# Scales of four row pairs in two halves, wider distances between the steps of the last stage, and projections in blocks of 24 rows with three neighbouring tokens a partition

**Profile.** How to read it: one execution, slowest core, us unless ns; L and a number is a source line. 1 busy time by engine, 2 the same in 40 slices (tenths; PEclk the granted TensorE clock), 3 DMA queues, 4 the chain that set the end, 5 groups by cost and what they waited for, 6 DMA issues and landing times. The chain is left out here.

```text
span 3139.8 us, 76991 instructions
## 1 busy us (share of the span) xinstructions
PE 2777.1 (88%) x17591; PEld 2307.8 (74%) x17591; DVE 2568.4 (82%) x7522; ACT 2089.4 (67%) x4903; POOL 1896.0 (60%) x4090
## 2 busy tenths in 40 slices
PE   6999999999996699999997888888888888888835
PEld 4777777777775699999997777777777777777713
DVE  5999999999995577777776888888898888888952
ACT  5999999999995455555553666666666666666620
POOL 4777777777773000000004888888888888888860
PEclk8999999999998899999999999999999999999957
DMA  4999999999999999999987977777777777777636
GB/s 124 305 318 316 317 315 316 316 316 317 316 317 275 346 356 361 361 358 361 361 330 269 305 228 234 228 233 227 234 227 234 229 232 228 233 227 233 186 126 230
DMA packets 916815, 867.03 MB, mean 276 GB/s; under 512 B 26054, under 2 KB 814028, under 8 KB 904460
## 3 DMA queue, kind: packets, MB, share of 16 engines
q1 hardware_dynamic: 865036, 790.22, 78.8%
q10 hardware_dynamic: 51200, 75.51, 6.4%
q0 software_dynamic: 512, 0.53, 0.1%
HBM read 487.99 MB, written 377.75 MB: 276 GB/s over the span
## 5 line engine op out<-in xcount | busy, mean ns | idle before, releaser
L421 DVE SCALAR_TENSOR_TENSOR stage<-ps_w,mask_T,gates 128x256 f32 (+1 forms) x1152 | 501.9, 479 | 70.1 <-ACT gates L528 55.1
L489 PE MATMUL ps_w<-w_hi,xT_hi 128*128 128x512 f32 x1152 | 506.6, 440 | 0.4 <-DVE xT_lo L408 0.4
L630 DVE TENSOR_TENSOR lo<-raw,hi 128x1152 fp32r<-128x1152 f32 x256 | 336.3, 1355 | 203.7 <-ACT hi L598 118.9
L598 ACT ACTIVATE hi<-raw 128x1152 fp32r (+1 forms) x256 | 304.7, 1241 | 282.1 <-PE ps_p L666 232.0
L301 POOL TENSOR_TENSOR small<-small,minus_half 128x12 f32<-128x12 f32 x196 | 446.5, 2278 | 28.4 <-issue 0.9
L490 PE MATMUL ps_w<-w_lo,xT_hi 128*128 128x512 f32 x1152 | 455.5, 395 | 0.0
L491 PE MATMUL ps_w<-w_hi,xT_lo 128*128 128x512 f32 x1152 | 455.1, 395 | 0.0
L528 ACT ACTIVATE gates<-ps_w 128x256 f32<-128x256 f32 x1152 | 402.8, 381 | 75.5 <-PE ps_w L491 56.8
L662 PE MATMUL ps_p<-hi 128*128 128x384 f32 x1152 | 393.7, 342 | 62.0 <-DVE lo L630 57.7
L793 POOL MEMSET minus_half<- 128x12 f32 x1 | 0.1, 108 | 697.5 <-POOLq L548 697.5
L513 ACT ACTIVATE xn<-xin,small 128x128 f32<-128x128 f32 x960 | 409.0, 490 | 9.8 <-POOL small L456 9.8
(11 more groups left out here) (174 smaller groups left out, 6388.4 us busy)
## 6 DMA issues: line engine op xcount, KB each, us to landing
sides_scratch<-stage SPq DMA_DIRECT2D x144, 1024.0 KB, 7.1
raw<-sides_scratch SPq DMA_DIRECT2D x96, 1536.0 KB, 8.4
xin<-in_x_dram SPq DMA_DIRECT2D x192, 384.0 KB, 4.9
normal_scratch<-xn SPq DMA_DIRECT2D x192, 384.0 KB, 6.7
product_scratch<-prod ACTq DMA_DIRECT2D x128, 576.0 KB, 8.4
prodT<-product_scratch SPq DMA_DIRECT2D x192, 384.0 KB, 4.3
x<-in_x_dram SPq DMA_DIRECT2D x192, 384.0 KB, 4.8
xn<-normal_scratch SPq DMA_DIRECT2D x192, 384.0 KB, 3.8
```

Of the source, the lines that this page charges most:

```text
L421: dve.scalar_tensor_tensor(stage[:, bass.ds(buf, 1), t, :, :, ii // 2, :, ii % 2].rearrange("p b s g c -> p (b s g) c"), ps_w[tile][:, 0:2 ...
L489: pe.matmul(dst[:], hi[:, at], w_hi[:], start=True, stop=False)
```

**Old kernel.**

| what | value |
|---|---|
| median of 3 runs | 3143.87 us (3141.54 to 3146.75) |
| profiled execution, its own time | 3141.93 us |
| profiled execution, span | 3139.8 us |
| PE, DVE busy | 2777.1 us (88%), 2568.4 us (82%) |
| ACT, POOL busy | 2089.4 us (67%), 1896.0 us (60%) |
| DMA | 867.03 MB, 276 GB/s over the span |

**Computes.**

```python
# x: (1, 384, 384, 128); one triangle-multiplication block, then a mixture of experts
a = ln(ln_c(x), ln_g, ln_b)
left  = mask * (a @ Wl + bl) * sigmoid(a @ Wgl + bgl)      # (1, 384, 384, 128)
right = mask * (a @ Wr + br) * sigmoid(a @ Wgr + bgr)
gate  = sigmoid(a @ Wg + bg)
out = einsum('bikc,bjkc->bijc', left, right)               # for each of 128 channels
x = x + (ln(out, cg, cb) @ Wo + bo) * gate
t = x.reshape(1, 384*384, 128)
n = ln_t(t)
logits = n @ gate_w.T + gate_b                             # 64 experts
probs = softmax(logits, axis=tokens)                       # each expert over all tokens
vals, idx = top_k(probs, 8)                                # 8 tokens of each expert
# the chosen tokens pass through their expert (128 -> 512 -> 128, gelu), are weighted
# and are added to t at idx
```

**Patch.** In the third stage the scales are made once for four pairs (`BATCH`), 48 values a partition instead of 12, in two halves: the variances and a first root in the first step of a group of four, a better root in the second. The power operation is replaced by a bit trick and one polynomial step. The products are turned seven pairs ahead instead of two, the new rows are normalised eight pairs behind instead of four, by GpSimd alone in one operation a pair, and the loops end eight steps later. GpSimd also keeps the candidates, which VectorE copied before. The normal rows are read from a different layout. In the first stage blocks have 24 rows, a partition holds three neighbouring tokens (3p, 3p+1, 3p+2), the rows are normalised in place, and a load waits until the normalised rows of its buffer have been stored.

```diff
-IB = 16
+IB = 24
-def steps(eng, step, count, body, lead, first=1):
+def steps(eng, step, count, body, lead, first=1, more=0):
...
-    for n in range((whole - 1) * body, (whole + 1) * body):
+    for n in range((whole - 1) * body, (whole + 1) * body + more):
...
-    xn_d = nc.dram_tensor("normal_scratch", [HALF, P, 2, T, C], F32).ap()
+    xn_d = nc.dram_tensor("normal_scratch", [HALF, 2, N, C], F32).ap()
+    x_threes = x.rearrange("a i (p t) c -> (a i) p t c", t=T)
...
+def first_root(pool, y, v, a):          # each line is followed by pool.drain()
+    pool.tensor_scalar(y.bitcast(U32), v.bitcast(U32), -0.5, float(0x5F1FFFF9), ALU.mult, ALU.add)
+    pool.tensor_tensor(a, y, y, ALU.mult)
+    pool.tensor_tensor(a, a, v, ALU.mult)
+    pool.tensor_scalar(a, a, -0.703952253, 0.703952253 * 2.38924456, ALU.mult, ALU.add)
+    pool.tensor_tensor(y, y, a, ALU.mult)
+def better_root(pool, y, v, a, b):      # a drain between the lines
+    pool.tensor_tensor(a, y, y, ALU.mult)
+    pool.tensor_tensor(a, a, v, ALU.mult)
+    pool.tensor_scalar(b, a, 0.375, -1.25, ALU.mult, ALU.add)
+    pool.tensor_tensor(b, b, a, ALU.mult)
+    pool.tensor_scalar(b, b, 1.0, 1.875, ALU.mult, ALU.add)
+    return pool.tensor_tensor(y, y, b, ALU.mult)
-def half_scale(pool, st, s, minus_half, done):
+def half_variance(pool, st, s):
...
-    pool.tensor_tensor(s[:, 3], s[:, 1], minus_half[:], ALU.pow).then_inc(done, 1)
-    pool.drain()
... (project)
-                after(sp, xT_done, pair * 2 + (2 - U))
-                sp.dma_start(xin[:, 2 * k:2 * k + 2, :].rearrange("p r (t c) -> p (r t) c", t=T),
-                             x_rows[bass.ds(pair * 2, 2)].rearrange("r p t c -> p (r t) c")).then_inc(x_loaded[k], 16)
+                after(sp, xn_kept[k], turn * 16)
+                sp.dma_start(xin[:, 2 * k:2 * k + 2, :],
+                             x_threes[bass.ds(pair * 2, 2)].rearrange("r p t c -> p r (t c)")).then_inc(x_loaded[k], 16)
-            AHEAD = 6
+            AHEAD = PAIRS - 4
...
-                    last = act.activation(xn[:, k, t, :], xin[:, k, t * C:(t + 1) * C], ACT.Identity,
+                    last = act.activation(xin[:, k, t * C:(t + 1) * C], xin[:, k, t * C:(t + 1) * C], ACT.Identity,
... (finish_rows)
-    LOAD, TURN, WEIGH = 6, 2, 1
-    ADD, RECORD, NORM1, TURN1, LOGITS, SEARCH, PLACES, EXPS = 1, 2, 4, 5, 6, 7, 8, 8
+    LOAD, PRODUCT, LOAD_X, TURN, WEIGH = 8, 7, 4, 2, 1
+    ADD, RECORD, NORM1, TURN1, LOGITS, SEARCH, PLACES, EXPS = 1, 2, 8, 10, 11, 12, 13, 14
+    BATCH = 4
+    X1N = 4
...
-                sp.dma_start(xn[:, pair.k % XN].rearrange("p h t c -> p (h t c)"),
-                             xn_d[bass.ds(pair.number(), 1)].rearrange("n p h t c -> p (n h t c)")
+                sp.dma_start(xn[:, pair.k % XN].rearrange("p h t c -> p (h t) c"),
+                             xn_d[bass.ds(pair.number(), 1)].rearrange("n h (t p) c -> p (n h t) c", t=T)
                              ).then_inc(xn_in[pair.k % XN], 16)
... (GpSimd)
+            def x1_normalise(pair):
+                seen = pair + RECORD
+                pool.wait_ge(scales_done, seen.group(BATCH, 3))
+                after(pool, x1T_done, pair.number(2 - 2 * X1N, 2))
+                at = slice(columns(seen, 1, 0).start, columns(seen, 1, 1).stop)
+                pool.tensor_tensor(x1n[:, pair.k % X1N].rearrange("p h t c -> p (h t) c"),
+                                   x1[:, pair.k].rearrange("p h (t c) -> p (h t) c", c=C),
+                                   small[:, slot(seen), 3, at].rearrange("p (n o) -> p n o", o=1)
+                                   .broadcast_to([P, 2 * T, C]), ALU.mult).then_inc(x1n_done, 1)
...
             def step(pair):
                 if (pair - ADD).exists():
                     for h in range(2):
                         residual(pair - ADD, h)
                 if (pair - NORM1).exists():
-                    after(pool, x1T_done, (pair - NORM1).number(-2, 2))
-                    over_std(pool, pair - NORM1, 1).then_inc(x1n_pool, 1)
-                if (pair + TURN).exists() or (pair - RECORD).exists():
-                    scales(pair)
+                    x1_normalise(pair - NORM1)
+                ended = pair - EXPS
+                if ended.exists() and ended.k % GROUP == GROUP - 1:
+                    keep_found(ended)
+                first = pair - pair.k % BATCH
+                if pair.k % BATCH < 2 and ((first - 1 + PRODUCT).exists() or (first - (RECORD + BATCH)).exists()):
+                    (variances, scales)[pair.k % BATCH](pair)
... (TensorE)
-                    for stage, at in ((gate, weigh), (tokens, turn), (product, turn), (tokens1, back)):
+                    for stage, at in ((gate, weigh), (tokens, turn), (product, pair + PRODUCT),
+                                      (tokens1, back)):
... (ScalarE)
-            def x1_normalise(pair):
... (VectorE)
-                    dve.wait_ge(scales_done, pair.number(1))
+                    dve.wait_ge(scales_done, seen.group(BATCH, 3))
...
-                dve.tensor_copy(cand_v[:, bass.ds(g, 1), :].rearrange("p g k -> p (g k)"), top_v[:, slot, :])
...
-                if (pair + TURN).exists():
+                if (pair + PRODUCT).exists():
                     for h in range(2):
-                        product_records(pair + TURN, h)
+                        product_records(pair + PRODUCT, h)
```

More of the change, by code:

```diff
@@ L287, in norm_scale, with then @@
     pool.drain()
-def half_scale(pool, st, s, minus_half, done):
+def first_root(pool, y, v, a):
+    def then():
+        pool.drain()
+    pool.tensor_scalar(y.bitcast(U32), v.bitcast(U32), -0.5, float(0x5F1FFFF9), ALU.mult, ALU.add)
+    then()
+    pool.tensor_tensor(a, y, y, ALU.mult)
+    then()
+    pool.tensor_tensor(a, a, v, ALU.mult)
+    then()
+    pool.tensor_scalar(a, a, -0.703952253, 0.703952253 * 2.38924456, ALU.mult, ALU.add)
+    then()
+    pool.tensor_tensor(y, y, a, ALU.mult)
+    then()
+def better_root(pool, y, v, a, b):
+    def then():
+        pool.drain()
+    pool.tensor_tensor(a, y, y, ALU.mult)
+    then()
+    pool.tensor_tensor(a, a, v, ALU.mult)
+    then()
+    pool.tensor_scalar(b, a, 0.375, -1.25, ALU.mult, ALU.add)
+    then()
+    pool.tensor_tensor(b, b, a, ALU.mult)
+    then()
+    pool.tensor_scalar(b, b, 1.0, 1.875, ALU.mult, ALU.add)
+    then()
+    return pool.tensor_tensor(y, y, b, ALU.mult)
+def half_variance(pool, st, s):
     pool.tensor_tensor(s[:, 1], st[:, :, 1], st[:, :, 4], ALU.subtract)
@@ L340, in _, with load @@
         def _(sp):
-            def load(pair, k):
-                after(sp, xT_done, pair * 2 + (2 - U))
-                sp.dma_start(xin[:, 2 * k:2 * k + 2, :].rearrange("p r (t c) -> p (r t) c", t=T),
-                             x_rows[bass.ds(pair * 2, 2)].rearrange("r p t c -> p (r t) c")).then_inc(x_loaded[k], 16)
+            def load(pair, k, turn):
+                after(sp, xn_kept[k], turn * 16)
+                sp.dma_start(xin[:, 2 * k:2 * k + 2, :],
+                             x_threes[bass.ds(pair * 2, 2)].rearrange("r p t c -> p r (t c)")).then_inc(x_loaded[k], 16)
             PAIRS = IB // 2
-            AHEAD = 6
+            AHEAD = PAIRS - 4
             def store(b, buf, piece):
@@ L359, in keep_normal @@
                 sp.wait_ge(xT_done, pair * 2 + 2)
-                sp.dma_start(xn_d[bass.ds(pair, 1)].rearrange("n p r t c -> p (n r t c)"),
-                             xn[:, 2 * j:2 * j + 2].rearrange("p r t c -> p (r t c)")).then_inc(xn_kept[j], 16)
+                sp.dma_start(xn_d[bass.ds(pair, 1)].rearrange("n r (p t) c -> p (n r) (t c)", t=T),
+                             xin[:, 2 * j:2 * j + 2, :]).then_inc(xn_kept[j], 16)
             def block_of_rows(b, buf):
@@ L373, in _ @@
             for pair in range(AHEAD):
-                load(pair, pair)
+                load(pair, pair, 0)
             for b in range(2):
@@ L507, in normalise @@
                 act.wait_ge(scale_done, row.group(2, 1))
-                after(act, xT_done, row.number(1 - U))
-                after(act, xn_kept[k // 2], row.q * 16)
                 s = small[:, k // 2]
@@ L694, in finish_rows @@
         x1 = sb("x1", [P, U, 2, T * C])
[L695 to L698, removed]
+        st = sb("st3", [P, 2, 2, BATCH, 2, T, 6])
+        small = sb("small3", [P, 2, 4, 2 * BATCH * 2 * T])
+        x1n = sb("x1n", [P, X1N, 2, T, C])
         x1T = [sb(f"x1T{n}", [C, N]) for n in range(4)]
@@ L710, in finish_rows @@
         ps_l = pb("ps3_l", [P, N])
-        loaded = [sem(f"p3_loaded{n}") for n in range(U)]
+        prod_in = [sem(f"p3_prod_in{n}") for n in range(U)]
+        x_in = [sem(f"p3_x_in{n}") for n in range(U)]
         stored = [sem(f"p3_stored{n}") for n in range(U)]
-        half_set = sem("p3_half")
+        kept = sem("p3_kept")
         st_set = sem("p3_st")
@@ L740, in finish_rows, with slot, columns @@
         block = stack.enter_context(nc.Block())
[L742 to L747, removed]
```

(102 more changed lines are left out.)

30 lines of the change are left out of this document (6 added, 24 removed).

**Forecast.** GpSimd was taken to bound the third stage at 6.80 us a pair; 3144 - 134 (192 pairs at 0.7 us saved) + 20 (longer pipeline) + 9 (larger last store) gave about 3039 us, range 2985 to 3095.

**Outcome.** The edit saved 3.4% of the run time.

The changed kernel takes 3039.03 us (median of 4 runs, 3032.43 to 3044.31) against 3145.19 us for the kernel before (also 4 runs): a ratio of 0.9663, with a 95% interval of 0.964 to 0.9686. The profiled execution has a span of 3040.3 us.

What follows compares the result with a forecast made beforehand.

Steps and rivals of the forecast that it cites:

- the pacemaker: Third stage: GpSimd, busy 879 us of the 1000 us window and waiting for no other engine, sets 6.80 us a pair.
- GpSimd's sum: Third stage: GpSimd's time after the change, 1.96 + 1.65 + 1.65 + 0.33 + 0.1, about 5.7 us a pair.
- The width estimate for 48 values: Third stage: a GpSimd operation on 48 values takes 0.29 us, estimated from 0.21 for 12 and 1.00 for 384.
- VectorE's term: Third stage: VectorE's 6.1 us busy a pair, less 0.3 for the copies that leave it, gives 5.8.
- an allowance for coupling: Third stage: three engines at 5.7 to 5.9 us, with GpSimd's scales in bursts, should give about 6.1 us a pair.
- the first stage stays: First stage: no change in time, since TensorE is busy 800 of 800 us and larger transfers bring nothing.
- The larger last block: End of the first stage: a block of 24 rows leaves 3.1 MB more to store, costing 8 to 10 us.
- the longer pipeline: Third stage: the longer pipeline gives back about 20 us at its ends.

**Why the total came out as predicted, and two of its terms did not.**

**The main cause.** GpSimd (POOL) set the pace of the third stage, and the change took enough work from it that VectorE and TensorE now do. The stage went from 1298.3 to 1116.6 us, from 6.80 to 5.85 us a pair of rows (its length over 191 steps). The prediction named GpSimd as the pacemaker because its busy time, drains and issue gaps filled the 1000 us window and it waited for nobody, while VectorE waited 69 us for its power. Two runs show it. With only the power left out of the old kernel, the old short distances kept, the stage took 5.98 us a pair, and VectorE was busy 881 of 900 us. With the power put back in the changed kernel it took 6.12 us, GpSimd was busy 852 of 900 us and waited for no other engine, and the whole rose from 3039.0 to 3106.3 us. The 182 us gained here, less 49 lost in the first stage and 33 in the second stage and the other stretches, are the 99.5 us between the two profiled executions.

**What gave how much.** With the power still in it, the batched kernel was at 6.12 against 6.80 us, and in both GpSimd was full, so its own work tells why. A pair's short operations fell from 1.06 to 0.36 us (one of 48 values takes 0.23 to 0.33 us, in place of four of 12 at about 0.21), the idle time between its instructions from 0.82 to 0.33, and the power from 2.26 to 2.02 (one of 8.03 us in place of four of 2.28). Against that the normalising, all of it now GpSimd's, rose from 0.83 to 1.47 us, and the copies added 0.09. Replacing the power by 11 short operations for four pairs gave the last 0.27 us, and no more, because VectorE and TensorE stand in the way: busy 884 and 881 of 900 us for 155 pairs, 5.7 us each. The wider distances did not show themselves as a source: the old ones carried 5.98 us, with the candidate copies still on VectorE. These took 0.09 us a pair in that run, so 0.04 of the 0.13 us by which it stayed behind are not explained. Wider distances alone were not tried.

**GpSimd's sum was a little high.** It was put at 5.7 us a pair. Measured, it is 900 us less 113 of waiting, over 155 pairs, 5.1 us: normalising took 1.47 instead of 1.65 us, issue gaps 0.10 instead of 0.33, and the scales of four pairs about 6.2 instead of 6.6. The width estimate for 48 values, 0.29 us, was right (0.23 to 0.34).

**VectorE's term was right by an inexact step.** Its 5.8 us were 6.1 less 0.3 for the candidate copies that leave it; it measured 5.7. But most of the 0.3 was not the copy's own work: the copy of values took 0.96 us in the kernel before and 0.17 us with the power left out, on the same engine. So that time comes back to VectorE even when the copies stay.

**The step that failed in the gain: an allowance for coupling.** The prediction put three engines at 5.7 to 5.9 us a pair, added some 0.2 us because they would hold each other up, and so forecast 6.1 us a pair and a saving of 134 us. The period was 5.8, the bare sum of VectorE, and the stage saved 182 us. Only two engines were near the bound; GpSimd had 0.7 us a pair to spare, and its bursts held nobody up: VectorE's wait for the scales, 69 us before, is gone.

**The step that failed outright: "the first stage stays".** TensorE was busy 800 of 800 us there, and the prediction concluded that larger transfers would bring nothing, which held. It was read as if the stage could not change at all. But a busy share of 100% is not full speed: with VectorE's loop written out TensorE was busy 800 of 800 us too and started 3917 matmuls in them, in place of 3866. And it gives no protection against a loss. The stage took 1003.0 instead of 953.9 us. The cause is VectorE's loop, whose body grew from 16 to 24 rows: at each of its 12 jumps back it stopped 2.2 to 2.5 us, and TensorE ran dry for about as long. At eight of these stops the granted clock was 0.83 over 10 us, so partly at 1.2 instead of 2.4 GHz. TensorE's 12 waits are 26.8 us; the low clock costs 0.17 of 10 us, 1.7 us, eight times, about 14 us as an estimate from these rows. That is some 40 of the 49.1 us; the other 9 are not taken apart. On average a jump cost 4.1 us. Written out without a loop, VectorE let the changed kernel finish the stage in 942.4 us and the whole in 2975.4. A 32-row body put into VectorE's loop of the old kernel, with nothing else changed, cost it 28.5 us in the stage and 0.8% in the whole.

**Why a longer body costs.** From 200 to 900 us the queues for instructions moved nothing before, and after they moved

```profile
q14 instruction: 56, 0.46, 0.2%
```

(packets, MB, share), about five packets a turn; the old kernel with 32 rows, where only VectorE's loop was changed, moved 52. They are spread over the turn, but each of the 12 stops has exactly one of them in it (for the stop from 605.4 to 607.7 us: `q14 instruction: 1, 0.01, 1.5%`), and so have eight of the nine stops with 32 rows; the ninth, 4.0 us long, has two. The instructions of the longer body were therefore loaded again in each turn, and that VectorE stood waiting for the one at the jump is the reading that fits. The Trainium skill, page "Runtime: NRT & Kernel Launch", section "Instruction fetch mechanics", says that a taken branch whose target is outside the instruction memory's current window of two pages has to fetch it by DMA before execution goes on. The trace agrees: 16 rows showed no such transfer and no stop, 24 and 32 rows showed both. The changed kernel with VectorE written out also loads instructions, 21 packets in that window, but in order and without a stop. How many instructions fit was not measured.

**The rival for the loss.** Stores of 1.5 MB went out in the first half of each block, and the DMA rate swung between 131 and 363 GB/s. Spread over the whole block they took away 32 us in which loads stood behind stores, but the rate swung as before, the stage took 1002.6 us and all 11 stops stayed. With VectorE written out the bursts stayed and the stops went. So the bursts are not the cause; an even rate was not tried.

**The small terms.** The larger last block was put at 8 to 10 us and the longer pipeline at 20; the gap before the second stage grew by 7.2 us, and the two ends of the third stage by 8.5 and 6.4. The second stage was not in the sum and grew by 8.9 us. The runs with the new layouts and blocks took 630 to 635 us there and those with the old ones 625 to 628, but no run takes this apart; it stays open.

The forecast of 3039 us met the measured 3039.0 by luck: 48 us too little gain in the third stage and 49 us of loss overlooked in the first cancelled. The pacemaker and the direction were right; the sum was not as good as its result.

**What to carry to other kernels.**

When an engine's busy time, drains and issue gaps fill a window and it waits for nobody, it is the pacemaker even if others are busier on paper; the gain from unloading it ends at the next busiest engine's own time a step. Small operations on GpSimd cost mostly by the instruction and should be batched over several steps; the power costs by the value. A stage whose busiest engine shows 100% can still lose, and even gain a little, so whatever lengthens a loop body has to be looked at: compare the instruction queues' packets in a window of the stage and look for a stop of the same length once per turn. When an engine's time is forecast from the trace before, ask whether an operation on it was long only because another engine worked beside it.

**What the runs showed of the hardware that was not expected.**

- GpSimd's power grows nearly in proportion to its values: 1.32 us for 6 a partition, 2.28 for 12, 8.03 for 48, so about 0.16 us a value and 0.4 us besides. An addition of 12 values took 0.21 us and a product of 48 took 0.29.
- The same stop of TensorE of about 2.2 us was followed by a granted clock of 0.83 over 10 us in 8 of 12 cases and by no fall in the other 4 (31 and 39 matmuls in 10 us, against 50 without a stop); with 32 rows in the old kernel it fell in 3 of 9. What decides it was not found.
- VectorE's copy of 8 values a partition took 0.96 us (median of 48) in the kernel before and 0.17 us with the power left out. In the three cases read before (at 2418.0, 2445.1 and 2499.7 us) it started 0.06 to 0.07 us after one of GpSimd's additions of 1.00 us and ended about with it; in the three read with the power left out (2406.8, 2430.9 and 2454.5 us) it started beside a short operation of 0.20 us. That the neighbour is the reason was not tried alone.
- Even the 16-row loop, with no stop, cost the first stage 11 us against the same instructions written out (953.9 and 943.0 us). The written-out form has no register operations beside VectorE's gating (projection times mask times gate), where the loop's body has one of about 0.09 us for each; that they are the 11 us is a guess and was not tried alone.
